# A decoder layer on one core: the expert stage's order around the second layer normalisation and the final one

### What is the reference?

```python
def _layernorm(x, axis=-1, eps=1e-05):
    m = jnp.mean(x, axis=axis, keepdims=True)
    v = jnp.var(x, axis=axis, keepdims=True)
    return (x - m) / jnp.sqrt(v + eps)
...
gate = xt @ wg                                   # wg: 256 x 8
top_val, top_idx = jax.lax.top_k(gate, TOP_K)    # TOP_K = 4
gs = jax.nn.softmax(top_val, axis=-1)
gs_eff = jnp.ones_like(gs) + gs - jax.lax.stop_gradient(gs)
h = jax.nn.relu(jnp.einsum('nd,ehd->neh', xt, w1))   # 8 experts, 256 -> 128
out_all = jnp.einsum('neh,eoh->neo', h, w2)          # 128 -> 256
out_k = jnp.take_along_axis(out_all, top_idx[:, :, None], axis=1)
out = jnp.einsum('nk,nko->no', gs_eff, out_k)
...
x = _layernorm(x + ffn(x))
```

### Which lines change?

The later half's sums (`x2_sum(3)`) go ahead of the first combine, with two of its four statistics between the steps of the gates, and its variance and root come after experts 2 and 4 in place of 5 and 7. Its normalisation on ScalarE stands after relu 1 of the second pair in place of relu 2. TensorE turns the later half's mixed rows before the hidden layer of expert 1, and the normalised rows two steps later than before. For pairs 0 to 2 the final normalisation is done by ScalarE (`final_norm`), with offsets from GpSimd (`final_offsets`); the third pair's root stands after split 5 of the last pair in place of 7. The last expert's two output halves go to two banks with a semaphore count each. The store loop and VectorE's loop over pairs are unrolled, and the last row is stored by ScalarE's queue.

```diff
--- before.py
+++ after.py
@@ -45,6 +45,7 @@
 EXPERT_BUFS = 4
 HID_BUFS = 4
 ROOT_AT = 7
+LAST_ROOT_AT = 5
 GUESS_AT = 5
 WARM = 6
 AHEAD = 2
@@ -114,6 +115,7 @@
         three_halves = sb("three_halves", [S, HB])
         minus_one = sb("minus_one", [S, HB])
         offset = sb("offset", [S, HB])
+        final_offset = sb("final_offset", [S, 2])
 
         vT = sb("vT", [128, B, C, S])
         skip_ctx = sb("skip_ctx", [S, B, D])
@@ -149,6 +151,7 @@
         ps_conv, ps_turn = [bank[5], *bank[0:3]], bank[6:8]
         ps_hidden, ps_expert = bank[3:5], [*bank[0:3], bank[5]]
         ps_gates = ps_expert[3], ps_turn[0]
+        ps_last = ps_expert[3], ps_turn[1]
 
 
         ld_w, ld_lora = [sem("ld_wq"), sem("ld_wk"), sem("ld_wvo")], sem("ld_lora")
@@ -190,7 +193,7 @@
         w_hi_ready, w_lo_ready, x2T_split, h_split, skip_ready = (
             sem("w_hi_ready"), sem("w_lo_ready"), sem("x2T_split"), sem("h_split"), sem("skip_ready"))
         h_done, h_ready, expert_done, combined = sem("h_done"), sem("h_ready"), sem("expert_done"), sem("combined")
-        final_ready = sem("final_ready")
+        final_ready, last_ready, final_mean, final_at = sem("final_ready"), sem("last_ready"), sem("final_mean"), sem("final_at")
 
         def half(n):
 
@@ -239,10 +242,11 @@
                         sp.wait_ge(conv_done, NH * n + i + u - TOEP_SLOTS + 1)
                         sp.dma_start(toep_sb[:, u], toep[bass.ds(i + u, 1)].rearrange("o p k m -> (o p) k m")
                                      ).then_inc(ld_toep[u], 16)
-            with sp.Fori(0, B) as b:
+            for b in range(B - 2):
                 sp.wait_ge(final_ready, b + 1)
-                sp.dma_start(out[bass.ds(b, 1)].rearrange("o s d -> (o s) d"),
-                             final[:, bass.ds(b, 1), :].rearrange("s o d -> s (o d)")).then_inc(stored, 16)
+                sp.dma_start(out[b], final[:, b]).then_inc(stored, 16)
+            sp.wait_ge(last_ready, 1)
+            sp.dma_start(out[B - 2], final[:, B - 2]).then_inc(stored, 16)
             sp.wait_ge(stored, 16 * B)
 
 
@@ -354,6 +358,13 @@
                         nc.scalar.copy(t[:].rearrange("p c (b s) -> p c b s", b=B)[:, :, 2 * pair:2 * pair + 2, :],
                                        ps_turn[q][:].rearrange("p (b c s) -> p c b s", b=2, c=C)).then_inc(x2T_ready, 1)
 
+            def final_norm(p):
+
+                act.wait_ge(final_at, p + 1)
+                for u in range(2):
+                    nc.scalar.activation(final[:, 2 * p + u], x2[:, 2 * p + u], ACT.Identity, bias=final_offset[:, u:u + 1],
+                                         scale=rstd[:, u:u + 1]).then_inc(final_ready, 1)
+
             def gate_exponent(n):
                 act.wait_ge(gating, GATING_OPS * n + GATE_SHIFTED)
                 nc.scalar.activation(soft[:, half(n)], soft[:, half(n)], ACT.Exp).then_inc(gate_exp, 1)
@@ -374,26 +385,31 @@
                 relu(e, e, e < HID_BUFS)
                 if e == 1:
                     gate_exponent(0)
+            relu(E, 0)
             log_variance(B + 1, HB)
             guess_root(B + 1, HB)
-            relu(E, 0)
             relu(E + 1, 1)
+            x2_norm(1)
             relu(E + 2, 2)
-            x2_norm(1)
             relu(E + 3, 3)
+            relu(E + 4, 4)
             x2T_out(1)
-            for k in range(E + 4, E * B // 2):
+            log_variance(B + 2, 2)
+            guess_root(B + 2, 2)
+            for k in range(E + 5, E * B // 2):
                 if k % E == GUESS_AT and k > E + GUESS_AT:
                     log_variance(B + 1 + k // E, 2)
                     guess_root(B + 1 + k // E, 2)
                 relu(k, k % E)
-                if k == E + 4:
-                    log_variance(B + 2, 2)
-                    guess_root(B + 2, 2)
-                if k == E + 6:
+                if k == E + 7:
                     gate_exponent(1)
+                if k % E == 1 and k > E + 1:
+                    final_norm(k // E - 2)
+            final_norm(B // 2 - 2)
             log_variance(B + B // 2 + 1, 2, 2)
             guess_root(B + B // 2 + 1, 2, 2)
+            act.wait_ge(last_ready, 2)
+            act.dma_start(out[B - 1], final[:, B - 1]).then_inc(stored, 16)
 
 
         @block.gpsimd
@@ -567,6 +583,15 @@
                 nc.gpsimd.tensor_tensor(apart[:, half(n)].rearrange("p b (e f) -> p b e f", e=E), theirs, own, ALU.subtract
                                         ).then_inc(gate_apart, 1)
 
+            def final_offsets(p):
+
+                pool.wait_ge(newton, ROOT_ONE * B + ROOT_MANY * (p + 2))
+                if p > 0:
+                    pool.wait_ge(final_ready, 2 * p)
+                nc.gpsimd.tensor_tensor(final_offset[:], moments[:, 0:2, 0], rstd[:, 0:2], ALU.mult).then_inc(final_mean, 1)
+                pool.wait_ge(final_mean, p + 1)
+                nc.gpsimd.tensor_tensor(final_offset[:], final_offset[:], minus_one[:, 0:2], ALU.mult).then_inc(final_at, 1)
+
             split_x2T(0)
             split_x2T(1)
             gates_apart(0)
@@ -576,16 +601,18 @@
             split_hidden(E + 1, 1)
             split_hidden(E + 2, 2)
             split_hidden(E + 3, 3)
+            split_hidden(E + 4, 4)
             split_x2T(2)
-            split_hidden(E + 4, 4)
+            split_hidden(E + 5, 5)
             split_x2T(3)
-            for k in range(E + 5, E * B // 2):
+            for k in range(E + 6, E * B // 2):
                 split_hidden(k, k % E)
-                if k == E + 5:
+                if k == E + 6:
                     gates_apart(1)
-                if k % E == ROOT_AT:
-                    p = k // E
+                p = k // E
+                if k % E == (ROOT_AT if p < B // 2 - 1 else LAST_ROOT_AT):
                     inverse_roots(B + 1 + p, ROOT_ONE * B + ROOT_MANY * p, 2)
+                    final_offsets(p - 1)
 
 
         @block.vector
@@ -906,52 +933,57 @@
                         scalar=row(weight, 2 * p + u)[:, e:e + 1], in1=row(x2, 2 * p + u),
                         op0=ALU.mult, op1=ALU.add).then_inc(combined, 1)
 
-            def finish(p, here=False, at=0):
-
-                if not here:
-                    dve.wait_ge(newton, ROOT_ONE * B + ROOT_MANY * (p + 2))
-                layernorm([row(x2, 2 * p + u) for u in range(2)], [row(final, 2 * p + u) for u in range(2)], final_ready, at)
-
             gate_order(0)
             x2_sum(2)
+            x2_sum(3)
             gate_rank(0)
             gate_soft(0)
+            nc.vector.bn_stats(stats[:, 0], x2[:, HB])
             gate_weight(0)
-            combine(0, 0, True)
-            x2_sum(3)
-            for e in range(1, E):
-                combine(0, e)
-                if e < 5:
-                    nc.vector.bn_stats(stats[:, e - 1], x2[:, HB + e - 1])
-                if e == 5:
+            nc.vector.bn_stats(stats[:, 1], x2[:, HB + 1])
+            for e in range(E):
+                combine(0, e, e == 0)
+                if e < 2:
+                    nc.vector.bn_stats(stats[:, e + 2], x2[:, HB + e + 2])
+                if e == 2:
                     variances(HB)
-                if e == 7:
+                if e == 4:
                     root_here(B + 1, HB)
                     nc.vector.scalar_tensor_tensor(out=offset[:], in0=moments[:, :, 0], scalar=-1.0, in1=rstd[:],
                                                    op0=ALU.mult, op1=ALU.mult).then_inc(offset_here, 1)
             dve.wait_ge(x2_ready, B)
             statistics([x2[:, 0], x2[:, 1]])
-            for e in range(4):
+            for e in range(5):
                 combine(1, e)
             gate_order(1)
-            combine(1, 4)
+            combine(1, 5)
             gate_rank(1)
-            combine(1, 5)
+            combine(1, 6)
             gate_soft(1)
-            combine(1, 6)
+            combine(1, 7)
             gate_weight(1)
-            combine(1, 7)
-            with dve.Fori(2, B // 2) as p:
-                for e in range(E):
+            for p in range(2, B // 2):
+                for e in range(E if p < B // 2 - 1 else E - 1):
                     combine(p, e)
                     if e == 0:
-                        finish(p - 2)
-                        statistics([row(x2, 2 * (p - 1)), row(x2, 2 * (p - 1) + 1)])
-
+                        dve.wait_ge(final_at, p - 1)
+                        statistics([x2[:, 2 * p - 2], x2[:, 2 * p - 1]])
+
+            def combine_last(u):
+
+                k = E * B // 2 - 1
+                b = B - 2 + u
+                dve.wait_ge(expert_done, k + 1 + u)
+                dve.wait_ge(combined, 2 * k - 1 + u)
+                nc.vector.scalar_tensor_tensor(
+                    out=x2[:, b], in0=ps_last[u][:, 0:D], scalar=weight[:, b, E - 1:E], in1=x2[:, b], op0=ALU.mult, op1=ALU.add
+                    ).then_inc(combined, 1)
+
+            combine_last(0)
+            combine_last(1)
```

(21 more changed lines are left out.)

### What did one profiled run look like?

The page is one execution under the profiler, slowest core; times in us unless marked ns, Lnnn a source line. Parts: engine busy times, 40 slices in busy tenths (PEclk is TensorE's granted clock), DMA queues, the critical chain, the costliest instruction groups (busy, mean ns, idle before and its releaser), DMA issues.

```text
span 205.6 us, 4393 instructions
## 1 busy us (share of the span) xinstructions
PE 185.4 (90%) x1292; PEld 140.3 (68%) x1292; DVE 154.1 (75%) x366; ACT 103.5 (50%) x432; POOL 121.9 (59%) x174
## 2 busy tenths in 40 slices
PE   7899999898989898979888999899999799999940
PEld 7568576666766675546464556456999799999930
DVE  0472559485867676787897899999899688986893
ACT  2265986969595978673114000043242684454410
POOL 2122354547476675968368999997744468656520
PEclk9997999999999999999999999999999999999997
DMA  5699600130000000501112233221000000010102
GB/s 148 174 310 390 265 26 3 43 88 5 0 0 5 0 0 10 201 0 51 54 51 77 77 102 106 78 85 42 0 3 0 0 5 2 0 56 0 51 0 102
DMA packets 10805, 13.40 MB, mean 65 GB/s; under 512 B 1537, under 2 KB 9857, under 8 KB 10401
## 3 DMA queue, kind: packets, MB, share of 16 engines
q1 hardware_dynamic: 10320, 13.09, 20.2%
q10 hardware_dynamic: 464, 0.07, 0.2%
HBM read 12.10 MB, written 1.05 MB: 64 GB/s over the span
## 4 chain that ended last, share of the span: by engine, by line
PE 31%; DVE 12%; issue 4%; DVEq 2%; ACT 1%
PE bank L1078 9%; PE bank L1197 4%; PE bank L1079 4%; PE bank L1198 4%; PE bank L1199 4%; DVE x_sb L904 3%; PE bank L1175 2%; DVE z L720 1%; DVE x_sb L825 1%; DVE stats L925 1%; ACT x_sb L345 1%; DVE stats L602 1%; DVEq L600 1%; DVE vT L729 1%; PE bank L1166 1%
## 5 line engine op out<-in xcount | busy, mean ns | idle before, releaser
L272 ACT ACTIVATE probs<-bank,bound 128x128 f32<-128x128 f32 x128 | 45.8, 393 | 5.1 <-DVE bound L663 5.1
L412 POOL TENSOR_TENSOR kM<-kT,const_sb 128x512 f32<-128x512 f32 x15 | 15.6, 1039 | 34.4 <-ACT kT L264 34.4
L559 POOL TENSOR_TENSOR hT_lo<-probs,hT_hi 128x256 fp32r<-128x256 f32 x32 | 23.7, 742 | 20.0 <-ACT hT_hi L369 11.5
L1078 PE MATMUL bank<-kv,toep_sb 128*128 128x512 f32 x64 | 33.1, 599 | 0.9 <-DVE z L720 0.7
L458 POOL TENSOR_TENSOR kv<-vT,ctx_c 128x512 f32<-128x512 f32 (+1 forms) x32 | 33.4, 1065 | 0.2 <-PE bank L1079 0.2
L663 DVE TENSOR_REDUCE bound<-bank 128x4 f32<-128x512 f32 x32 | 20.6, 686 | 15.4 <-PE bank L1014 15.4
L272 ACT ACTIVATION_READ_ACCUMULATOR probs<-bank,bound 128x1 f32 x128 | 29.8, 233 | 0.0
L904 DVE SCALAR_TENSOR_TENSOR x_sb<-bank,weight,x_sb 128x256 f32<-128x256 f32 (+1 forms) x64 | 26.9, 476 | 3.1 <-PE bank L1199 2.4
L1022 PE MATMUL bank<-const_sb,probs 128*128 128x128 f32 x128 | 20.7, 288 | 6.2 <-ACT probs L272 6.1
L293 ACT ACTIVATE logs<-nw_h 128x1 f32<-128x1 f32 (+2 forms) x14 | 2.9, 207 | 46.0 <-DVE nw_h L612 46.0
L720 DVE TENSOR_TENSOR z<-bank,ctx_c 128x512 f32<-128x512 f32 x32 | 21.2, 682 | 2.8 <-PE bank L1079 2.1
(11 more groups left out here) (106 smaller groups left out, 413.8 us busy)
## 6 DMA issues: line engine op xcount, KB each, us to landing
toep_sb<-in_toep SPq DMA_DIRECT2D x32, 128.0 KB, 2.1
ffn_sb<-in_ffnT SPq DMA_DIRECT2D x2, 1024.0 KB, 8.2
xT_sb<-in_xT SPq DMA_DIRECT2D x8, 128.0 KB, 5.1
x_sb<-in_x SPq DMA_DIRECT2D x1, 1024.0 KB, 8.3
ctx_r<-in_ctx_rows SPq DMA_DIRECT2D x1, 1024.0 KB, 10.3
ctx_c<-in_ctx_cols SPq DMA_DIRECT2D x1, 1024.0 KB, 10.8
out<-x SPq DMA_DIRECT2D x8, 128.0 KB, 1.7
w_sb<-in_WT SPq DMA_DIRECT2D x2, 256.0 KB, 3.6
```

The costliest lines, as they stand in the source:

```text
L272: ins = nc.scalar.activation(probs[:, c, t, r * S:(r + 1) * S], ps_heads[c][t][:, r * S:(r + 1) * S], ACT.Exp, bias=bound[:, c, t, r:r + 1 ...
L559: nc.gpsimd.tensor_tensor(hT_lo[:, u], hT[:, u], hT_hi[:, u].bitcast(F32), ALU.subtract).then_inc(h_split, 1)
L1078: mm(ps_conv[slot][:], near, kv[:, slot], start=True, stop=False)
```

### What were the times without the change?

| what | value |
|---|---|
| time, median of 3 runs | 207.88 us |
| time of the profiled execution | 207.44 us |
| its span in the trace | 205.6 us |
| TensorE busy | 185.4 us (90%) |
| VectorE busy | 154.1 us (75%) |
| GpSimd busy | 121.9 us (59%) |
| ScalarE busy | 103.5 us (50%) |
| TensorE busy, 160 to 170 us | 8.84 of 10 us |
| TensorE busy, 170 to 190 us | 20.00 of 20 us |
| TensorE busy, 196 to 206 us | 1.67 us |

### What happened to the run time?

The edit saved 1.3% of the run time.

| | before | after |
|---|---|---|
| time, median of 4 runs each | 208.00 us (206.64 to 208.83) | 205.62 us (205.27 to 206.04) |
| span of the profiled execution | 205.6 us | 204.0 us |

The ratio of the times is 0.9874, with a 95% interval of 0.9835 to 0.9914: 1.3% faster.

A forecast was written before the change was run, and what follows sets the result against it. TensorE was taken to set the expert stage's time. Order 0.9, banks 0.2, minus 0.1 for GpSimd's steps, and stores 0.8 sum to 1.8 us, from 207.88 to 206.1 us, range 204.6 to 207.8.

The forecast's parts named there:

- the stage order: Expert stage: earlier variance closes TensorE's 1.11 us hole, less a 0.2 to 1 us relu wait; net 0.9 us, likeliest 0.3 to 1.5.
- the last expert's two banks: End of expert stage: VectorE's first last-expert combine can start half an expert sooner, after the previous expert's combines; 0.2 us gained.
- GpSimd's root steps: Before the last two splits: six steps with the offsets, 0.20 us each, can cost 0.2 us; counted as 0.1.
- the stores: Kernel's end: two tiles stored earlier, no loop and the last store on ScalarE's queue gain 0.8 us.
- The norms on ScalarE: Third pair's normalisation moved off VectorE: hides behind the logarithm and exponential, gains nothing.
- The rival: Expert stage: VectorE's first combine about 1.5 us later, banks fill; TensorE loses about 2.5 us against 1.5 gained, 208.9 us.
- Within 1%: Whole kernel: time changes by no more than 1%; chance 0.51.
- faster by over 1%: Whole kernel: time falls by more than 1%; chance 0.44.

### Why was the prediction right, and where it was wrong?

The prediction was 206.1 us (204.6 to 207.8), as a sum of 0.9 us from the stage order, 0.2 from the last expert's two banks, minus 0.1 for GpSimd's root steps, and 0.8 from the stores. The medians were 205.62 after and 208.00 before. Times on the common clock are counted in each trace from the start of the last two matmuls of the convolution, as the traces reach the expert stage up to 1.5 us apart. On it the change is worth 3.09 us: 1.87 up to the end of the last normalisation, of which the stage order carries 1.61, and 1.22 in the tail from there to the end.

- **The main cause: VectorE's variance of the later half comes 3.1 us earlier.** With only VectorE's part of the new order kept (and the turn, or transpose, of mixed rows that feeds it), TensorE's last matmul starts at 51.61 us on the common clock, as against 51.80 in the changed kernel, 53.43 with the whole order put back, and 53.52 before. With the order put back alone, the kernel took 207.19 us in place of 205.62. The mechanism was foreseen: before, the logarithm on ScalarE waited 2.93 us for the variance, the relu stood behind it, and TensorE stood still for 1.11 us. The other moves of the new order (on ScalarE and GpSimd, TensorE's later turns, VectorE's later gate steps) gained nothing: without them the last matmul starts 0.19 us earlier.
- **The step that failed: the size of the order's term.** The prediction had the variance 1.5 us sooner, let ScalarE's normalisation then delay the next relu, and so charged TensorE another 0.2 to 1 us, net 0.9. The variance came at 12.81 us on the common clock in place of 15.94, so the normalisation ran from 16.04 and the relu behind it ended at 18.65. TensorE did not wait for it. The order gave 1.6 us: the hole (TensorE standing still before a hidden layer) of 1.1 to 1.2, 0.4 in the turns of the normalised rows, and the rest elsewhere.
- **Moving the relu was not the cure.** A kernel with the relu ahead of the logarithm, and the late variance kept, closed the hole and stayed at 53.42; the wait moved to the turns of the normalised rows.
- **The stores: right in kind, 0.8 was too small.** The tail after the last normalisation went from 3.38 to 2.16 us, 1.2. The reasons were given as two tiles stored earlier, no loop, and ScalarE's queue. The kernel before with the unrolled stores and the last one on ScalarE's queue had a tail of 2.19 us although four stores still went out together, so without the loop the earlier tiles gave nothing. With the loop put back in the changed kernel, where two stores are left at the end, the tail was 2.84; so they would have given 0.54 had the loop stayed. The loop's pace is the cost: an issue takes 0.34 us in it and 0.33 outside, but the next one starts 0.89 us later while the last rows become ready 0.37 us apart. The Trainium skill (DMA: Bandwidth & Descriptors, Rules for kernel authors) says that spreading transfers over issuing engines does not help bandwidth and "only saves sequencer issue time"; the traces agree, as 1.73 to 1.80 us pass from the end of the last issue to the end of the span in each of the four store arrangements. No run separates the unrolling from the second queue. By an estimate from the traces the second queue gives about 0.1 us: two unrolled issues for rows 0.37 us apart took 0.81 us on the sync queue alone (199.33 to 200.14 in the kernel with the norms back on VectorE) and 0.68 over two queues (201.55 to 202.23 in the changed one).
- **The norms on ScalarE: counted as nothing for the third pair, right in that, but a cost elsewhere.** With them back on VectorE the last normalisation ended 0.48 us earlier. The prediction gave GpSimd's extra steps a cost of up to 0.2 us; they hold the split before the last expert for 1.53 us where four steps without the offsets hold it for 0.97, TensorE waits 0.26 us for that expert's low part where it waited nothing (and 0.16 us at the last expert instead), and VectorE's last four combines start later. That these steps are the reason is read from the traces. How much a root after the last split would bring was not tried.
- **Two banks: 0.2 us was too much for the changed kernel.** In it the last expert's first combine starts at 197.73, right behind the combines of the expert before it, and TensorE is through with both halves at 197.60. One bank would have been ready as well. With the norms back on VectorE the first combine starts at 196.70, 0.24 us before TensorE is through at 196.94, and there the two banks do help. Both are read from the traces; no kernel with one bank was run.
- **The rival, VectorE late to the first combine and TensorE stopped by full banks, did not come about.** VectorE's first combine started at 9.19 us on the common clock (154.71), against 8.63 before, 0.56 us later and not 1.5, and no wait of TensorE for combines shows.

The measured time lies within the range and on the faster side of the likeliest case. The medians differ by 2.4 us and the traces, on the common clock, by 3.1, where the sum said 1.8. Order (0.7), stores (0.4) and the small terms together (0.26 where 0.1 was counted) make up the missing 1.3. That the time came within 0.5 us of the forecast is in part luck, as the medians show less of the gain than the stage does. The two profiled spans differ by 1.6 us only, as the changed kernel's trace reached the expert stage 1.5 us later than that of before. "Within 1%" had the higher chance (0.51); the measured 1.3%, with an interval of 0.9 to 1.7%, speaks for "faster by over 1%" (0.44) without settling it.

### What carries over to other kernels?

Where an engine's queue is held by one late input, look for what makes the input late, and move that; moving the held instruction past it only helps if nothing behind needs the same input. At the end of a kernel, count the issues of the last stores one by one from the time when each row is ready: a queue on which issues start further apart (0.89 us in the loop here) than the rows appear (0.37 us) builds a line that the transfers have no part in. Before work is moved to a less busy engine, look at what that engine feeds in the same stretch: a share of 61% over the span hid a place where GpSimd had no slack.

### What did the runs show of the hardware?

- Issuing a store of 128 KB takes 0.33 to 0.36 us on the sync queue or ScalarE's, with fixed addresses or in a loop with computed ones (one of 0.43 us was seen). In the loop the next issue starts 0.89 us after the one before it, so two took 1.23 us and four 3.00; with fixed addresses two on one queue, for rows 0.37 us apart, took 0.81.
- From the end of the last issue to the end of the span 1.73 to 1.80 us passed, with two or four stores at the end, on one queue or two.
- Two-column steps on GpSimd that wait for each other take 0.20 us each and follow at 0.27 us.
- The same code ahead of the expert stage reached it between 144.01 and 145.52 us in eight traces, which part in their first 12 us (eight early matmuls take 2.3 or 3.8 us). A change of half a per cent cannot be read from single spans here; it can from a common event.
